# Attention product over both parts of v at once: two streams in place of three, and a correction of o in two steps

### What does this kernel compute?

```python
x = x + attn(cond(x, cond_128, ...), Wq, Wkv, Wo)      # x: (64, 32, 512)
x = x + ffn(conv(x, cond_128, fside), W_org, lora_down, lora_up, lora_keys, Wq)

def attn(hidden_states, Wq, Wkv, Wo):
    q = (hidden_states @ Wq).reshape(b, s, 32, 16)
    k, v = split(hidden_states @ Wkv)                   # 16 columns each
    scores = einsum('bqhd,bkd->bhqk', q, k) * scale     # + ALiBi bias, causal mask
    attn = softmax(scores)
    out = einsum('bhqk,bkd->bqhd', attn, v).reshape(b, s, h)
    return out @ Wo
```

### What does the change do?

The stationary tile of the attention product becomes the high and the low part of one element's v side by side, 64 columns each. Two matmuls per element (with the high and the low part of the probabilities) replace three. The upper 64 rows of the result hold the product with v's high part, the lower 64 rows that with v's low part; the product low x low is now formed too. ScalarE rounds the upper rows. VectorE takes the difference of the upper rows and their rounding into a scratch tile (in `soft`), and in a second operation adds the lower rows. `out_proj` runs its eight matmuls with o's high part first and waits for the low part only ahead of the last four, except in the last group. GpSimd writes the tile of v in two operations, and the clearing of that tile is gone.

```diff
+        def av_part(half, q, s=HI):
+            return avbank[q][64 * s:64 * s + 64].rearrange("p a (b h s) -> p h s (a b)", b=2, h=HC)[:, 4 * half:4 * half + 4]
...
+        def o_left(half, q):
+            return soft[64 * half:64 * half + 64, 4 + q, :].rearrange("p (h s b) -> p h s b", h=PH, b=4)
...
             def attend(b, q):
...
-                    vs = [vdiag[:, (s * GB + n) * 4 * HD:(s * GB + n + 2) * 4 * HD] for s in (HI, LO)]
-                    ps = [probsT[:, s, n].rearrange("p a b -> p (a b)") for s in (HI, LO)]
-                    mm = split_mm(avbank[q][:, m // 2, m % 2 * GT:(m % 2 + 1) * GT],
-                                  vs[HI], vs[LO], ps[HI], ps[LO], True, True)
+                    v_both = vdiag[:, n].rearrange("p s n -> p (s n)")
+                    for s in (HI, LO):
+                        mm = pe.matmul(avbank[q][:, m // 2, m % 2 * GT:(m % 2 + 1) * GT], v_both,
+                                       probsT[:, s, n].rearrange("p a b -> p (a b)"), start=s == HI, stop=s == LO)
...
             def out_proj(b, q):
                 pe.wait_ge(o_hi, 2 * (NQ * b + q + 1))
+                if is_last(b):
+                    pe.wait_ge(o_lo, 2 * (NQ * b + q + 1))
+                for c in range(PH):
+                    for s in (HI, LO):
+                        pe.matmul(attn_row(b, q), o_of(b)[:, HI, c, q * P:(q + 1) * P], W["wo"][:, s, c, :],
+                                  start=c == 0 and s == HI, stop=False)
                 pe.wait_ge(o_lo, 2 * (NQ * b + q + 1))
                 for c in range(PH):
-                    os = [o_of(b)[:, s, c, q * P:(q + 1) * P] for s in (HI, LO)]
-                    mm = split_mm(attn_row(b, q), os[HI], os[LO], W["wo"][:, HI, c, :], W["wo"][:, LO, c, :],
-                                  c == 0, c == PH - 1)
+                    mm = pe.matmul(attn_row(b, q), o_of(b)[:, LO, c, q * P:(q + 1) * P], W["wo"][:, HI, c, :],
+                                   start=False, stop=c == PH - 1)
                 mm.then_inc(wo_mm, 1)
...
-            pool.memset(vdiag[:].bitcast(F32), 0.0).then_inc(zeroed, 1)
...
             def v_spread(g):
...
+                for s in (HI, LO):
+                    last = pool.tensor_tensor(
+                        vdiag[:, :, s, :].rearrange("p b (c d) -> p b c d", c=4),
+                        vnat.rearrange("p (s b e) -> p s b e", s=2, b=GB)[:, s, :, HD:2 * HD].unsqueeze(2)
+                        .to_broadcast((P, GB, 4, HD)),
+                        kp("quad").unsqueeze(1).unsqueeze(3).to_broadcast((P, GB, 4, HD)), ALU.mult)
+                last.then_inc(v_ready, 1)
...
             def o_rest(b, q):
                 dve.wait_ge(o_hi, 2 * (NQ * b + q + 1))
+                dve.wait_ge(p_lo23, 2 * (b + 1))
                 for half in range(2):
-                    dve.tensor_tensor(o_part(b, LO, half, q), av_part(half, q),
-                                      o_part(b, HI, half, q).bitcast(F32), sub).then_inc(o_lo, 1)
+                    dve.tensor_tensor(o_left(half, q), av_part(half, q),
+                                      o_part(b, HI, half, q).bitcast(F32), sub).then_inc(o_part_lo, 1)
+                for half in range(2):
+                    dve.wait_ge(o_part_lo, 2 * (NQ * b + q) + half + 1)
+                    dve.tensor_tensor(o_part(b, LO, half, q), av_part(half, q, LO), o_left(half, q), add)\
+                       .then_inc(o_lo, 1)
```

More of the change, by code:

```diff
@@ L94, in build @@
         x1_last = nc.alloc_sbuf_tensor_at("x1_last", [P, NQ, DIM], F32, offset=kdiag_at)
-        vdiag = sb("vdiag", [P, (2 * GB + 1) * 4 * HD], F32R)
+        vdiag = sb("vdiag", [P, GB, 2, 4 * HD], F32R)
         kv_hl = sb("kv_hl", [P, 2, GT], F32R)
@@ L136, in q_half @@
             return q_x[:, s, :].rearrange("p (b c s) -> p b c s", b=GB, c=PH)[:, :, 2 * k:2 * k + 2, :]
-        def av_part(half, q):
-            return avbank[q][0:64].rearrange("p a (b h s) -> p h s (a b)", b=2, h=HC)[:, 4 * half:4 * half + 4]
+        def av_part(half, q, s=HI):
+            return avbank[q][64 * s:64 * s + 64].rearrange("p a (b h s) -> p h s (a b)", b=2, h=HC)[:, 4 * half:4 * half + 4]
         def is_last(b):
@@ L251, in build @@
             sem("s_rec"), sem("s_norm"), sem("s_tr"), sem("p_hi"), sem("p_lo01"), sem("p_lo23"))
-        av_mm, o_hi, o_lo = sem("av_mm"), sem("o_hi"), sem("o_lo")
+        av_mm, o_hi, o_part_lo, o_lo = sem("av_mm"), sem("o_hi"), sem("o_part_lo"), sem("o_lo")
         wo_mm, x1_add = sem("wo_mm"), sem("x1_add")
@@ L348, in _ @@
             load_by_block("worg")
-            sp.wait_ge(zeroed, 3)
+            sp.wait_ge(zeroed, 2)
             sp.wait_ge(kv_hi, 1)
@@ L601, in _ @@
             mix(1)
-            pe.wait_ge(zeroed, 3)
+            pe.wait_ge(zeroed, 2)
             pe.wait_ge(agg_done, 1)
@@ L875, in _ @@
             kv_split(0)
-            act.wait_ge(zeroed, 3)
+            act.wait_ge(zeroed, 2)
             act.wait_ge(kv_lo, 1)
@@ L1087, in v_spread @@
             def v_spread(g):
-                pool.wait_ge(zeroed, 3)
+                pool.wait_ge(zeroed, 2)
                 pool.wait_ge(v_tr, g + 1)
```

### What did one profiled run look like?

One profiled execution on the slowest core, in us unless ns is written; L12 is line 12 of the kernel. 1 busy time (PEld: TensorE's weight loads), 2 busy tenths in 40 slices (PEclk: granted clock), 3 DMA queues, 4 the chain that ended last, 5 costly groups with the idle time before them and its releaser, 6 DMA issues.

```text
span 373.5 us, 6130 instructions
## 1 busy us (share of the span) xinstructions
PE 350.3 (94%) x2152; PEld 308.9 (83%) x2152; DVE 283.4 (76%) x503; ACT 158.2 (42%) x309; POOL 159.4 (43%) x140
## 2 busy tenths in 40 slices
PE   3899888798999999999999999999998998999996
PEld 2689777687898988989898988989897886889895
DVE  2959999988568965988579965988469889864642
ACT  4735765452326412562326413562226325442300
POOL 5496576893438205760348305650227139000000
PEclk9999999999999999999999999999999999999999
DMA  8859102300332113310341113400343010431011
GB/s 279 298 121 303 42 0 86 113 2 0 112 95 84 23 56 86 138 28 0 112 126 44 26 51 93 109 0 1 113 106 92 2 56 26 145 84 30 0 58 56
DMA packets 23219, 29.88 MB, mean 80 GB/s; under 512 B 2464, under 2 KB 12832, under 8 KB 23200
## 3 DMA queue, kind: packets, MB, share of 16 engines
q1 hardware_dynamic: 22448, 28.18, 25.2%
q10 hardware_dynamic: 752, 1.45, 1.1%
HBM read 19.13 MB, written 8.39 MB: 74 GB/s over the span
## 4 chain that ended last, share of the span: by engine, by line
PE 64%; DVE 4%; POOL 4%; DMA 2%; ACT 1%; issue 1%; POOLq 0%; DVEq 0%
PE rows L413 9%; PE rows L414 8%; PE rows L415 8%; PE feat L413 7%; PE feat L414 7%; PE feat L415 7%; PE score L413 4%; PE score L414 4%; PE score L415 4%; PE aux L413 2%; PE aux L414 2%; PE aux L415 2%; POOL soft L1117 2%; POOL soft L1106 1%; DMA swap<-x 1%; DVE smx L1334 1%
## 5 line engine op out<-in xcount | busy, mean ns | idle before, releaser
L1106 POOL TENSOR_TENSOR soft<-soft,smx 128x512 f32<-128x512 f32 x32 | 33.9, 1064 | 53.0 <-DVE smx L1334 52.9
L1093 POOL TENSOR_TENSOR vdiag<-tmp,keep 128x1024 fp32r<-128x1024 f32 x8 | 16.2, 2029 | 77.8 <-PE aux L415 77.7
L812 ACT ACTIVATE soft<-soft 128x512 f32<-128x512 f32 x32 | 20.1, 630 | 54.2 <-POOL soft L1106 54.1
L1117 POOL TENSOR_TENSOR soft<-soft,srec 128x512 f32<-128x512 f32 x32 | 36.5, 1142 | 9.8 <-DVE srec L1341 9.4
L413 PE MATMUL feat<-y,wd 128*128 128x256 f32 x128 | 36.8, 288 | 0.0
L414 PE MATMUL feat<-c,wq 128*128 128x256 f32 x128 | 36.2, 283 | 0.0
L414 PE MATMUL feat<-y,wd 128*128 128x256 f32 x128 | 36.2, 282 | 0.0
L415 PE MATMUL feat<-c,wq 128*128 128x256 f32 x128 | 36.2, 282 | 0.0
L415 PE MATMUL feat<-y,wd 128*128 128x256 f32 x128 | 36.1, 282 | 0.0
L413 PE MATMUL feat<-c,wq 128*128 128x256 f32 x128 | 36.1, 282 | 0.0
L766 ACT ACTIVATE probsT<-soft 128x512 fp32r<-128x512 f32 x32 | 20.4, 638 | 20.2 <-DVE soft L1352 20.1
(11 more groups left out here) (235 smaller groups left out, 1101.3 us busy)
## 6 DMA issues: line engine op xcount, KB each, us to landing
xin<-swap SPq DMA_DIRECT2D x16, 256.0 KB, 2.7
staging<-in_x SPq DMA_DIRECT2D x6, 512.0 KB, 3.9
x<-in_x SPq DMA_DIRECT2D x12, 256.0 KB, 2.8
swap<-x SPq DMA_DIRECT2D x12, 256.0 KB, 2.7
out<-x SPq DMA_DIRECT2D x12, 256.0 KB, 2.0
kdiag<-kv_hl SPq DMA_DIRECT2D x60, 32.0 KB, 2.0
wq_raw<-in_wq SPq DMA_DIRECT2D x2, 512.0 KB, 8.0
wo_raw<-in_wo SPq DMA_DIRECT2D x2, 512.0 KB, 10.4
```

The lines of the kernel that those rows point to most:

```text
L812: act.activation(soft[:, p, :], soft[:, p, :], ACT.Exp).then_inc(s_exp, 1)
L1093: pool.tensor_tensor(vdiag[:, 0:2 * GB * 4 * HD].rearrange("p (n c d) -> p n c d", c=4, d=HD), vnat.rearrange("p (n e) -> p n e", e=2 * HD ...
L1106: pool.tensor_tensor(s, s, smx[:, p, :].unsqueeze(2).to_broadcast((P, 2 * HC, SEQ)), ALU.subtract).then_inc(s_sub, 1)
L1117: pool.tensor_tensor(s, s, srec[:, p, :].unsqueeze(2).to_broadcast((P, 2 * HC, SEQ)), ALU.mult).then_inc(s_norm, 1)
```

### How long did it take before?

| | |
|---|---|
| time before, median of 3 runs | 376.1 us (376.01 to 376.62) |
| profiled execution: its own time | 375.4 us |
| its span | 373.5 us |
| TensorE matmuls (PE) | 350.3 us busy, 94%, 2152 instructions |
| VectorE (DVE) | 283.4 us busy, 76%, 503 instructions |
| ScalarE (ACT) | 158.2 us busy, 42% |
| GpSimd (POOL) | 159.4 us busy, 43% |
| granted TensorE clock | full in all 40 slices |

### What happened to the run time?

Run time went up by 1.9%.

The changed kernel takes 383.29 us (median of 4 runs, 382.31 to 383.73) against 376.06 us before (4 runs). The ratio is 1.0186, with a 95% interval of 1.017 to 1.0202: 7.2 us slower. The profiled execution took 383.73 us, its span is 381.9 us.

A forecast was written before the change was run, and what follows sets the result against it. TensorE was taken to bound the middle groups and VectorE the two ends. From 376.1 us: 4.8 gained and 0.3 of stalls in the middle, 2.0 lost in group 0, 4.2 in the tail, giving 377.8 us (range 374.8 to 380.3).

The forecast's parts named there:

- the tail: Groups 6 and 7: added corrections delay the last attention product by 1.9 us and the convolution by about 2.3, together 4.2 us lost.
- the gain on TensorE: Attention product: one of three matmuls per batch dropped, 64 in all, 8 per group, saving 0.96 us per group.
- the size of the VectorE work: Corrections of o: two added VectorE operations per half-group at 0.70 us each, 2.8 us more per group.
- the extra additions should hide: Groups 1 to 5: low parts ready about 5.2 us after the attention product starts; 4.8 us gained, 0.3 us of new stalls.
- the head: Group 0: VectorE is saturated and the output product waits for it, so 2.0 of the 2.8 us are lost.
- The other side that was named: Both ends absorb the added VectorE work, losing only 2.5 us together: 374.1 us; chance of faster by over 0.2%: 0.24.

### Why was the prediction wrong?

The prediction was 377.8 us, slower by 1.7 us, with a range of 374.8 to 380.3 us. The direction was right. The measured 383.29 us lies above the range.

**The main cause of the slowdown** is the VectorE work that the change adds, two more operations of 0.70 us for each half-group, 2.8 us per group. With o's low part formed in one subtraction again (the product with v's low part is then left out of the result), and everything else of the change kept, the kernel took 368.36 us, 14.9 us less than the changed kernel and 7.6 us less than the one before (375.94 us). The same extra work put into the kernel before made it 390.61 us, 14.7 us more. So the change gains 7.6 us on TensorE and pays 14.9 us for it through VectorE. Set beside the kernel with one subtraction, the trace of the changed kernel is 2.4 us later at group 1's attention product, loses 7.4 us in the five middle groups and 5.8 us in the tail.

**Right: the gain on TensorE.** It was put at 0.12 us for each of 64 matmuls. The half of an attention product went from 1.43 to 0.95 us in the trace, which is the 0.96 us per group of the forecast. That the whole kernel without the added work gained 7.6 us, about 64 x 0.12, is partly luck. In its trace the two ends kept only 0.9 us of their 2.9 us. The middle groups gained 6.3 us: beyond the 4.8 us of the matmuls it was 0.19 us per group around the output product and 0.49 us of waiting ahead of group 1's base product. The Trainium skill ("TensorE: Matmul & The Clock Gate", section "Wait — 56ns, not 53.3ns?") has the pitch of warm matmuls as columns / 2.4 GHz plus about 2.5 ns; an estimate from it for 256 columns is 109 ns. The trace shows 120 ns, and that decides; with 0.23 us for 512 columns it too has a pitch that grows with the streamed columns.

**Right: the size of the VectorE work.** Two operations over 64 partitions took 1.40 to 1.42 us. The Trainium skill ("VectorE: DVE Perf Modes", section "The TRN2 errata") gives (N + 151) / 0.96 ns for a float32 operation on two tensors, where N is the elements per partition; for 512 that is an estimate of 691 ns, and the trace agrees with 0.70 us. Working on half the partitions makes such an operation no cheaper here.

**Wrong: "the extra additions should hide" in the middle groups.** This step failed. Groups 1 to 5 were to gain 4.8 us and lose 0.3 us to stalls. In the trace they lost 1.1 us (1.79 us late at group 1's attention product, 2.89 us at group 6's), so the step was off by 5.6 us, most of the miss. Groups 1 to 4 still gained 0.2 to 0.3 us each, where 0.96 us less their share of the stalls was forecast; group 5 lost 2.0 us. The prediction compared only the low parts with the output product's high streams, and that reading was close: they were ready 5.3 us after the attention product started, against 5.2 forecast. It did not follow what stands behind them on VectorE. Three costs were there:
- The output product's two waits for low parts, 0.33 to 0.43 us per group, where 0.3 us had been set for all five.
- The residual that starts the exchange through memory comes behind all eight operations: 8.58 us after the attention product in place of 7.50. VectorE then idled 0.58 us for the exchanged rows, everything behind slid, and the base product started another 0.36 to 0.48 us later in each of groups 1 to 4, waiting for y's low part from VectorE.
- In group 5 no mixing product stands between the queries and the convolution. There the late exchange hit TensorE directly, by waits of 0.85 and 2.14 us, 2.8 us more than the 0.21 us before. Of this, 1.45 us came from a slow write of the exchange in this one execution (see the last section), and no run shows that the added work causes it. Without it the middle would, by an estimate from these rows, have gained 0.3 us, still some 4 us short of the forecast.

With one subtraction in groups 1 to 5 alone the kernel took 376.08 us, 7.2 us less than the changed one. The residual then came 6.36 us after the attention product, and the wait in group 5's convolution shrank to 0.20 us. That shows the middle's loss to be the added work and not the shorter product, which that kernel keeps.

**Mis-sized: the tail.** It was put at 4.2 us and measured 5.5 us (8.4 us late at the end against 2.89 us at group 6's attention product). The mechanism held: group 6's corrections delay the last row sums, GpSimd delivers the last probabilities late, and group 7's corrections stand ahead of the convolution. The delay of the last attention product was 2.5 us and not 1.9, and that of the convolution behind it 2.9 us and not 2.3. Part of the latter is the clock: after a wait of 2.48 us TensorE's granted clock was 0.53 for 3.6 us, so mostly at 1.2 GHz, the lower of its two levels, and the eight matmuls of a half took 1.73 us where they take 0.95 us in the middle groups. In the kernel with the output product in its old order, which in the last group does the same work behind the same waits and whose clock stayed full there, that stretch from the attention product to the convolution took 9.58 us in place of 10.24; from this the clock's share is an estimated 0.7 us. The prediction had no term for the clock.

**About right: the head.** 2.0 us was forecast and the lag at group 1's attention product is 1.79 us. But 0.78 us of it was already there at 44 us, before the first correction, so the change cost 1.0 us net of its shorter product from there on. The added work alone cost 2.2 us in that stretch: it took 52.25 us in the changed kernel and 50.09 us with one subtraction.

**The other side that was named**, that the two ends absorb the work for 374.1 us, did not come: with the two steps left in groups 0, 6 and 7 only, the middle's gain of 6.3 us was gone at the end of the span.

**The output product's new order** is a good part of the change. With it undone, the changed kernel took 392.65 us, 9.4 us more. A part of that is the lower clock behind the longer waits, in four middle groups 1.4 us each.

### What carries over to other kernels?

When work moves from a full engine to one that is 76% busy, follow the second engine's fixed order to the next thing that a transfer or the full engine waits for, and check that chain in every stage: the stage with the least work in between (here group 5, without a mixing product) pays most. An average idle share of 24% did not hide 2.8 us per 42 us period, because the added operations stood ahead of what TensorE waits for next: the low parts for the output product, y's low part for the base product, and in group 5 the exchange through memory. Streams whose inputs are ready early belong first in an accumulation, as they turned a wait of 2.0 us ahead of the output product into one of 0.2 us in its first half here.

### What did the runs show of the hardware?

A wait of TensorE can cost more than it lasts. In the kernel with the old order, waits of 1.88 to 1.99 us ahead of the output product were followed by a stretch at half the full clock in four of five middle groups (granted clock 0.68 in the window of group 1), with a pitch of 0.43 us for 512 columns in place of 0.23, and a further loss of 1.4 us. The length of the wait alone did not decide it. The two waits of 1.88 us in that kernel had different ends: full clock in group 4, 0.61 in group 5. In the changed kernel a wait of 1.85 us in group 0 was followed by a granted clock of 0.62 over 3.3 us. In the kernel with one subtraction everywhere, a wait of 2.99 us ahead of the last attention product was followed by the full clock, as were the waits of 1.38 to 1.50 us with two steps in the kernel before. The lower pitch is the 426.7 ns that the Trainium skill ("TensorE: Matmul & The Clock Gate", section "Wait — 56ns, not 53.3ns?") has for 512 columns at 1.2 GHz, and the trace agrees.

The write of the exchange does not always take the same time. In the changed kernel the first read of a group's exchange was issued 2.31 to 2.32 us after the first write in groups 0 to 4, but 3.76 us after it in group 5, against 2.31 us before, by these rows of the DMA queue's timeline after and before:

```profile
274.03 0.38 SPq L325 DMA_DIRECT2D swap<-x  x1
277.79 0.33 SPq L330 DMA_DIRECT2D xin<-swap  x1
```

```profile
272.14 0.38 SPq L321 DMA_DIRECT2D swap<-x  x1
274.45 0.33 SPq L326 DMA_DIRECT2D xin<-swap  x1
```

That is 1.45 us of the 2.8 us lost there. The kernel before has such a write too, in group 1 (3.95 us); there TensorE waited 0.45 us ahead of the base product behind it, which it did in no other of its groups 1 to 4. The kernel with the old order does all of the added work, and there the first read of every group came 2.3 us after the write. So the slow write does not simply go with the added work; what causes it stays open.
